# Attention outputs divided in separate buffers for even and odd halves, inverses later, value products in twos, and another order in the middle stage

**Trace summary.** One profiled execution on the slowest core, in us unless ns is written; L12 is line 12 of the kernel. 1 busy time (PEld: TensorE's weight loads), 2 busy tenths in 40 slices (PEclk: granted clock), 3 DMA queues, 4 the chain that ended last, 5 costly groups with the idle time before them and its releaser, 6 DMA issues. The chain is left out here.

```text
span 946.6 us, 12914 instructions
## 1 busy us (share of the span) xinstructions
PE 791.8 (84%) x3682; PEld 386.6 (41%) x3682; DVE 508.8 (54%) x1448; ACT 424.5 (45%) x925; POOL 411.4 (43%) x753
## 2 busy tenths in 40 slices
PE   3848999889889998853695989788479999999995
PEld 2322333323323322223461223222257777777774
DVE  3748777767666765014428768672024444444445
ACT  2422555545545654511131457567314444444442
POOL 0831676425333242212221222342337677777774
PEclk9965999999999999955986799899779999999998
DMA  5485331100110110120076462232100000000001
GB/s 167 150 267 117 80 85 29 44 19 14 42 35 13 42 30 18 28 72 10 0 213 188 127 174 68 73 120 75 56 12 0 0 0 1 0 1 0 0 0 45
DMA packets 52206, 57.09 MB, mean 60 GB/s; under 512 B 13338, under 2 KB 39291, under 8 KB 52142
## 3 DMA queue, kind: packets, MB, share of 16 engines
q1 hardware_dynamic: 52148, 56.42, 21.3%
HBM read 34.70 MB, written 15.40 MB: 53 GB/s over the span
## 5 line engine op out<-in xcount | busy, mean ns | idle before, releaser
L660 ACT ACTIVATE top<-ps 128x512 f32<-128x512 f32 (+3 forms) x384 | 161.3, 497 | 156.5 <-PE ps L608 152.5
L591 PE MATMUL ps<-mid 96*128 96x512 bf16 (+3 forms) x576 | 192.3, 362 | 27.0 <-PEq L230 11.5
L608 PE MATMUL ps<-mid 99*128 99x512 bf16 (+3 forms) x576 | 182.4, 340 | 28.1 <-DMA mid<-top 9.5
L694 DVE CUSTOM_DVE_ANT_0 ps<-ps,keep 128x512 f32<-128x512 f32 (+3 forms) x384 | 183.9, 503 | 28.6 <-PE ps L591 27.4
L1374 PE MATMUL ps<-xp,wp 128*128 128x512 f32 (+1 forms) x600 | 146.9, 394 | 8.3 <-POOL wp L1467 8.3
L628 PE MATMUL ps<-top,mid 128*33 128x512 f32 (+3 forms) x768 | 150.5, 515 | 0.4 <-ACT top L660 0.4
L1374 PEld LDWEIGHTS ps<-xp,wp 128*128 128x128 f32 (+1 forms) x600 | 113.4, 189 | 34.1 <-issue 9.2
L777 POOL TENSOR_SCALAR_AFFINE_SELECT top<-top 128x128 f32<-128x128 f32 x256 | 72.4, 302 | 115.5 <-ACT top L660 110.7
L608 PEld LDWEIGHTS ps<-mid 99*128 99x128 bf16 x576 | 56.0, 100 | 152.6 <-issue 59.5
L698 DVE TENSOR_REDUCE top<-ps 128x1 f32<-128x512 f32 x128 | 88.0, 688 | 49.6 <-PE ps L591 49.6
L660 ACT ACTIVATE mid<-ps 128x512 f32<-128x512 f32 (+1 forms) x192 | 81.5, 493 | 62.2 <-PE ps L608 60.0
(11 more groups left out here) (201 smaller groups left out, 835.2 us busy)
## 6 DMA issues: line engine op xcount, KB each, us to landing
mid<-part_scratch SPq DMA_DIRECT2D x9, 1152.0 KB, 8.9
part_scratch<-top SPq DMA_DIRECT2D x18, 384.0 KB, 5.0
top<-in_w SPq DMA_DIRECT2D x16, 396.0 KB, 4.0
part_scratch<-top SPq DMA_DIRECT2D x18, 256.0 KB, 5.0
top<-inverse_scratch SPq DMA_DIRECT2D x16, 256.0 KB
mid<-part_scratch SPq DMA_DIRECT2D x9, 384.0 KB, 3.9
top<-in_w SPq DMA_DIRECT2D x8, 384.0 KB, 5.5
part_scratch<-top SPq DMA_DIRECT2D x18, 128.0 KB, 5.9
```

The source lines that it names most:

```text
L591: nc.tensor.matmul(ps[:, s_bank(turn), 0:w], queries(pair, m)[0:PARTS, i * P:(i + 1) * P], keys(pair, m)[0:PARTS, c * 512:c * 512 + w], st ...
L608: nc.tensor.matmul(ps[:, ST_BANK + n % AHEAD, 0:w], keys(pair, m)[0:STACK, j * P:(j + 1) * P], queries(pair, m)[0:STACK, q0:q0 + w], start ...
L660: nc.scalar.activation(pr[:, n % RING, 0:w], ps[:, ST_BANK + n % AHEAD, 0:w], ACT.Exp, scale=0.25).then_inc(p_ready, 1)
L694: ins = nc.vector.tensor_tensor_reduce(bank, bank, msk[:, 512 - w:512], -1.0 if low else 1.0, 3e38 if low else -3e38, ALU.add, ALU.min if ...
```

**Timings so far.**

- time, median of 3 runs: 946.36 us (945.02 to 949.48)
- time of the profiled execution: 948.34 us
- span of its profile: 946.6 us
- TensorE (PE) busy: 791.8 us (84%)
- VectorE (DVE) busy: 508.8 us (54%)
- ScalarE (ACT) busy: 424.5 us (45%)
- GpSimd (POOL) busy: 411.4 us (43%)
- granted TensorE clock, mean: 0.907 of full

**Reference program.**

```
xn = layernorm(x)
# layer 0: differential attention, 16 heads of two maps each (16 wide), values 32 wide
a1 = softmax(q1 k1^T * scale + causal);  a2 = softmax(q2 k2^T * scale + causal)
out = (a1 - lam * a2) @ v                      # per head
out = group_norm(out over tokens and head width) * gn_w + gn_b
s = (out * (1 - LAMBDA_INIT)) @ Wo
g = silu(mxfp4(xn) @ mxfp4(weight)^T + bias)
x = x + s * g
xn = layernorm(x)
# layer 1: causal attention, 16 heads of width 16
s = attention(xn) @ Wo + bo
g = silu(experts(xn))                          # 16 experts of 176, top 4 by routing, and a shared one
x = x + s * g
```

**Change tried.**

- The outputs of the second map get two buffers, `n1_odd` and `n1_even`, by the parity of the group. The repeated inverses get one buffer for the odd column half and one for the even, with a semaphore each.
- The reciprocals and their trip to memory for the even half move from the end of the group's last pair to step 3 of the next pair, for the odd half from step 12 to step 20. GpSimd's multiplications and VectorE's combination move one pair later.
- The last output copies are issued inside the attention's block; the last multiplications move out of it.
- Value products are issued in groups of two blocks (in the second attention fours from block 8 on), and the ring of exponentials has 8 places where it had 10.
- In `middle`, the output projection no longer waits for the gate; gating is split in two parts, transposes run two tiles behind, router logits get their own bank and are computed tile by tile, values get four banks, routing comes earlier on VectorE. The ring of split projections has 5 places, not 6.

```diff
-                if f > 0 and (first or c == 1):
-                    sp.wait_ge(combined, 2 * (f - 1) + c + 1)
+                if f > 1 and first:
+                    sp.wait_ge(combined, 2 * (f - 2) + c + 1)
...
                 sp.wait_ge(inv_w, 16 * (2 * f + c + 1))
-                if 2 * f + c > 0:
-                    sp.wait_ge(scaled, 2 * f + c)
+                if f > 0:
+                    sp.wait_ge(scaled, 2 * (f - 1) + c + 1)
+                rd = repeated(c)
...
-                RING = 10
-                VGROUP, LAG = 4, 1
+                RING, LAG = 8, 1
+
+                GROUPS = [(b, b + 2) for b in range(0, 8 if not first else PAIR, 2)]
+                if not first:
+                    GROUPS += [(b, b + 4) for b in range(8, PAIR, 4)]
+                GROUP_AT = {(hi + LAG) % PAIR: (lo, hi) for lo, hi in GROUPS}
...
-                QUANT_PAIR = {0: 0, 1: 1, 2: 2, 3: 3, 6: 4}
+                QUANT_PAIR = {0: 0, 1: 1, 2: 2, 3: 3, 4: 4}
...
-                            if h == 3 and k == 18:
-                                inverted(dve, f, 0)
-                            if h == 0 and f > 0 and k == 12:
-                                inverted(dve, f - 1, 1)
-                            if first and h in (0, 1) and f > 0 and k == 15:
-                                combine(dve, f - 1, h)
+                            if h == 0 and f > 0 and k in (3, 20):
+                                inverted(dve, f - 1, 0 if k == 3 else 1)
+                            if first and h in (1, 2) and f > 0 and k == 15:
+                                combine(dve, f - 1, h - 1)
...
-                            if h in (0, 1) and f > 0 and k == 8:
-                                scale(pool, f - 1, h)
+                            if h in (1, 2) and f > 0 and k == 8:
+                                scale(pool, f - 1, h - 1)
...
-                        scale(pool, LASTF, 0)
...
                             if pair > 0:
                                 outputs(sp, pair - 1, 1)
+                            if f > 0 and h == 0:
+                                inverses(sp, f - 1, 0)
                             if pair + 1 < N:
                                 ahead(pair + 1)
+                            outputs(sp, pair, 0)
                             if f > 0 and h == 0:
                                 inverses(sp, f - 1, 1)
-                            outputs(sp, pair, 0)
-                            if h == 3:
-                                inverses(sp, f, 0)
+                        inverses(sp, LASTF, 0)
+                        outputs(sp, N - 1, 1)
...
-                env["last_outputs0"](sp)
                 sp.dma_start(bia[:, :], env["fb"]).then_inc(ldb, 16)
+                env["last_inverses0"](sp)
...
-                env["last_inverses0"](sp)
...
-                pe.wait_ge(g2_ok, NT)
-                pe.wait_ge(ldw, 64)
-                for t in range(NT + 1):
+                for t in range(NT + 3):
...
-                    if t >= 1:
-                        q = t - 1
+                    if 2 <= t < NT + 2:
+                        q = t - 2
+                        if q < 2:
+                            pe.wait_ge(g2_ok, (4, NT)[q])
...
-                    if EARLY <= u < EARLY + 4:
-                        routing(u - EARLY)
+                    if 1 <= u < 5:
+                        routing(u - 1)
```

More of the change, by code:

```diff
@@ L75, in program @@
     ctx = ExitStack()
-    KEEP, TOP = 37568 // 4, 76288 // 4
+    KEEP, TOP = 39616 // 4, 76288 // 4
     MID = ROOM // 4 - KEEP - TOP
@@ L144, in program @@
         combT = sb("combT", [51, NC, 512], BF16, keep)
+        rd_keep = sb("rd_keep", [P, 512], F32, keep)
         row_stats = sem("row_stats")
@@ L401, in attention @@
             if first:
-                o1, n1 = oT, sb("n1", [P, NC, 512], F32)
-                rd = sb("rd0", [P, 2, 512], F32)
+                o1, n1_odd = oT, sb("n1_odd", [P, NC, 512], F32)
+                rd_odd = [sb(f"rd_odd{m}", [P, 512], F32) for m in range(2)]
+                rd_even = (rd_keep, sb("rd_even", [P, 512], F32))
                 osb_odd = sb("osb_odd", [P, 512], F32)
                 cd = sb("cd0", [P, NC, 2, 32], F32)
-            else:
-                o1, n1 = oT[:, 0:2, :], oT[:, 2, 0:512]
-                rd, osb_odd = oT[:, 2, 512:T], oT[:, 3, 0:512]
+                kept = here[1]
+                n1_even = sb("n1_even", [P, NC, 512], F32)
+            else:
+                o1, n1_odd = oT[:, 0:2, :], oT[:, 2, 0:512]
+                rd_odd, osb_odd = oT[:, 2, 512:T], oT[:, 3, 0:512]
                 cd = oT[:, 3, 512:512 + 128].rearrange("p (c a i) -> p c a i", c=NC, a=2)
-            kept = here[1]
+                kept = here[1]
+                n1_even = sb("n1_even1", [P, 512], F32, here)
+                rd_odd, rd_even = (rd_odd,), (rd_keep,)
             o_evac = sem(f"o_evac{layer}")
             outs = [sem(f"outs{layer}_{c}") for c in range(NC)]
-            inv, inv_w, inv_r, scaled = (sem(f"{n}{layer}") for n in ("inv", "inv_w", "inv_r", "scaled"))
+            inv, inv_w, scaled = (sem(f"{n}{layer}") for n in ("inv", "inv_w", "scaled"))
+            inv_r = [sem(f"inv_r{layer}_{c}") for c in range(NC)]
             combined = sem("combined0") if first else scaled
@@ L419, in attention, with second, repeated @@
             LASTF = N // 4 - 1
+            def second(f):
+                return n1_odd if f % 2 == 1 else n1_even
+            def repeated(c):
+                return rd_odd if c == 1 else rd_even
             def columns(c):
@@ L428, in outputs @@
                 sp.wait_ge(o_evac, o + 1)
-                if f > 0 and (first or c == 1):
-                    sp.wait_ge(combined, 2 * (f - 1) + c + 1)
+                if f > 1 and first:
+                    sp.wait_ge(combined, 2 * (f - 2) + c + 1)
                 src = osb_odd if c == 1 else osb
                 if first:
-                    for m, to in ((0, o1[32 * h:32 * h + 32, f, columns(c)]), (1, n1[32 * h:32 * h + 32, c, :])):
+                    for m, to in ((0, o1[32 * h:32 * h + 32, f, columns(c)]), (1, second(f)[32 * h:32 * h + 32, c, :])):
                         at, row = 64 * m, 16 * (2 * h + m)
@@ L440, in outputs @@
                         at, row = 32 * (m + 2 * half), 16 * (2 * h + m)
-                        to = n1[row:row + 16, :] if half else o1[row:row + 16, f, columns(c)]
+                        to = second(f)[row:row + 16, :] if half else o1[row:row + 16, f, columns(c)]
                         sp.dma_start(to, src[at:at + 16, :]).then_inc(outs[c], 16)
@@ L450, in inverses @@
                 sp.wait_ge(inv_w, 16 * (2 * f + c + 1))
[L451 to L452 removed]
+                if f > 0:
+                    sp.wait_ge(scaled, 2 * (f - 1) + c + 1)
+                rd = repeated(c)
                 if first:
                     for m in range(2):
[L455 to L459 removed]
+                        sp.dma_start(rd[m], rscr[0][f, c, :, m, :].unsqueeze(1).to_broadcast([4, 32, 512])
+                                     ).then_inc(inv_r[c], 16)
+                else:
+                    sp.dma_start(rd[0], rscr[1][f, c].rearrange("h m t -> (h m) t").unsqueeze(1)
+                                 .to_broadcast([8, 16, 512])).then_inc(inv_r[c], 16)
             def inverted(dve, f, c):
@@ L473, in scale @@
                 if not first and c == 1:
-                    nc.gpsimd.tensor_tensor(to, to, n1, ALU.add).then_inc(num_sum, 1)
+                    nc.gpsimd.tensor_tensor(to, to, second(f), ALU.add).then_inc(num_sum, 1)
                     pool.wait_ge(num_sum, f + 1)
-                pool.wait_ge(inv_r, READS * (2 * f + c + 1))
+                pool.wait_ge(inv_r[c], READS * (f + 1))
                 if first:
-                    nc.gpsimd.tensor_tensor(n1[:, c, :], n1[:, c, :], rd[:, 1, :], ALU.mult)
-                    nc.gpsimd.tensor_tensor(to, to, rd[:, 0, :], ALU.mult).then_inc(scaled, 1)
+                    n1, rd = second(f)[:, c, :], repeated(c)
+                    nc.gpsimd.tensor_tensor(n1, n1, rd[1], ALU.mult)
+                    nc.gpsimd.tensor_tensor(to, to, rd[0], ALU.mult).then_inc(scaled, 1)
                 else:
-                    nc.gpsimd.tensor_tensor(to, to, rd, ALU.mult).then_inc(scaled, 1)
+                    nc.gpsimd.tensor_tensor(to, to, repeated(c)[0], ALU.mult).then_inc(scaled, 1)
             def combine(dve, f, c):
@@ L486, in combine @@
                 to = o1[:, f, columns(c)]
-                nc.vector.scalar_tensor_tensor(to, n1[:, c, :], lamv[:, 1:2], to, ALU.mult, ALU.add).then_inc(combined, 1)
+                nc.vector.scalar_tensor_tensor(to, second(f)[:, c, :], lamv[:, 1:2], to, ALU.mult, ALU.add).then_inc(combined, 1)
                 dve.wait_ge(combined, 2 * f + c + 1)
                 nc.vector.bn_stats(st6o[:, f, c, :], to).then_inc(row_stats, 1)
-            def last_outputs(sp):
-                outputs(sp, N - 1, 1)
             def last_inverses(sp):
```

(77 more changed lines are left out.)

6 lines of the change are left out of this document (3 added, 3 removed).

**Outcome.** Run time went down by 4.9%.

The kernel takes 899.84 us (897.61 to 900.19, 4 runs) against 947.09 us before (945.02 to 949.48, 4 runs): ratio 0.9509, 95% interval 0.9485 to 0.9534. The profiled execution took 899.72 us, with a span of 898.0 us.

What follows compares the result with a forecast made beforehand. The first attention stage was taken as bound by TensorE, idling at group handovers. The sum 946.4 - 18 - 5 - 7 - 3 - 3 - 3 + 8 = 915 us became 918 us for other waits, range 902 to 935.

Steps and rivals of the forecast that it cites:

- The mechanism of the handovers: First attention's three handovers: GpSimd's wait for inverses and SyncE's for the single `n1` idle TensorE; 18 us counted of 24.
- its handover: Second attention: its one handover loses its waits through the two buffers and later moments, 5 us.
- the allowance of 8 us for twice as many switches: Value products (float32) against score products (bfloat16): twice as many switches, and a shorter ring, cost 8 us, priced by no row.
- the earlier outputs and inverses: End of the first attention: last outputs and their inverses, both moved into the open, come about 7 us earlier.
- the output projection: Between the attentions: it starts after gating products on VectorE that it needn't wait for; 3 us gained.
- logits and routing: Router logits in idle slots of TensorE, and routing earlier, give 3 us.
- the two terms of 3: The output projection freed from gating products, 3 us, and router logits in idle slots with earlier routing, 3 us.
- The experts: The wait before 692.29 us comes down by 3 us through the same move.
- The last 3 us: The sum of 915 us raised to 918 us, since some of the gain will be met by other waits.
- The rival of the prediction: TensorE nearly full between handovers: some 100 more switches take back 35 us and more, ending near 953 us; slower 0.06.

**Why the prediction was right and wrong.**

**The main cause.** The kernel became 47.2 us faster (48.6 us by the spans), mostly because TensorE no longer stands still where one group of four pairs hands over to the next. The pairs around the three handovers of the first attention took 134.3 us and take 112.3, a gain of 22.0 us; the two pairs of the second attention that have such waits gained 9.4 us. In the first attention there were two waits, each with its own cause: output copies held back by the single buffer, and multiplications on GpSimd that waited for the inverses and held up the next pair's maxima. With a second output buffer and a ring of 8 alone, in the kernel before, the pair that had taken 23.42 us took 18.94, and the kernel 935.6 us against 947.1, although the shorter ring slowed every pair. With the reciprocals, multiplications and SyncE's order at their old places, and all else of the change kept, the other wait came back and the kernel took 912.8 us against 899.8: 5.9 us of it by the end of the first attention, and 7.3 in two pairs of the second. Another 10.6 us came between the attentions, from an earlier start of the middle stage and its new order.

**The mechanism of the handovers was as forecast, its size too small.** The prediction read about 8 us at each of three handovers of the first attention, counted 18 of 24, and 22.0 came. Holding back a quarter of what the rows showed had no row behind it: one wait of 1.34 us at the third handover is all that was left.

**The second attention was mis-sized.** The prediction gave its handover 5 us; 9.4 came. Two waits stood there in the trace before. Timeline of the kernel before:

```profile
601.26 0.35 DVE L467 RECIPROCAL keep<-keep 128x32 f32<-128x32 f32 x1 [5.69 <-DMA keep<-mid]
...
601.92 0.61 PE L591 MATMUL ps<-mid 96*128 96x512 bf16 x1 [4.76 <-DVE mid L694]
...
635.46 0.38 PE L608 MATMUL ps<-mid 99*128 99x512 bf16 x1 [2.26 <-DMA mid<-mid]
```

The prediction named neither of them. The first is the even half's reciprocal at step 18 of the group's last pair, too early for its denominators: with the old moments put back it returned as a wait of 5.29 us. The second is the output copies behind the single buffer: with the second buffer and the shorter ring alone that pair took 16.68 us, not 19.25.

**The step that failed is the allowance of 8 us for twice as many switches** between value products and score products, and for a shorter ring. The sum took the cost as added time. With the groups of two alone, in the kernel before, the kernel took 944.0 us against 947.5: 3.5 us less (ratio 0.9932 to 0.9974), not 8 more. That is an error of some 11 us, the largest of all. The price of a switch was not small. From the starts of the products it is about 0.22 us for each added group, an estimate: 1.3 us for each pair, and 21 us for the 96 groups added in the first attention. But TensorE had been waiting for an estimated 1.4 us in each pair of the kernel before. Four blocks of value products in a row held up the scores that ScalarE needs: its waits for them lasted up to 1.7 us, and up to 1.0 with twos. Twos put the cost where the idle time had been, and a full pair kept its 18.3 to 18.6 us (18.46 with twos). That the two sizes are so close is luck; the prediction had priced neither.

The shorter ring costs nothing with twos: a full pair takes 18.46 us with 10 places and with 8. With fours it does. In the kernel after, fours put back gave 907.8 us, 8.0 us more, of which the last two pairs show 3.5 us (32.8 against 29.3); most of the rest comes from the ring, as fours with 8 places slow a full pair from 18.4 to 18.8 us, and ScalarE then waits 18.1 of 60 us for a free place, where with fours and 10 places it never did. So twos also pay for the memory that the second buffers take.

**Between the attentions** the prediction put 7 us on the earlier outputs and inverses, 3 on the output projection and 3 on logits and routing. By the first output copy of the second attention the kernel was 12.8 us ahead in that stretch, and 10.6 us two pairs later, mostly because pair 1 there ran at a lower clock (see the last section). The parts fell otherwise: the block starts 4.4 us sooner after the first attention, but the last inverses come only 4.0 us sooner, not 7, since from their block's start they took 18.0 us where they had taken 17.6 (their read was issued 0.7 us sooner after that start, and GpSimd had it after 10.0 us, not 9.0); the projection gains another 2.7 us, as forecast; the rest of the stage another 5.7. With the old order of the middle stage put back alone the kernel took 904.65 us, 4.8 us more, which answers to the two terms of 3.

**The experts** gained 3.5 us, forecast 3. The last 3 us that the prediction took off for waits it could not name had nothing behind them. The rival of the prediction, switches that take back 35 us and more and end at 953 us, did not happen. Its price was too high (some 21 us are estimated, not 35), but above all it too counted the price as time, and none of it showed as time in the undisturbed pairs.

**The clock** followed. At the third handover of the kernel before, in the window from 360 to 370 us, TensorE was busy for 6.83 us and had a granted clock of 0.83; after, all windows of 10 us from 90 to 370 us show 1.00. The Trainium skill, "TensorE: Matmul & The Clock Gate", section "What's actually happening", says that the clock is gated to half by how busy TensorE has been recently. The trace agrees: the group of eight value products that follows the wait of 3.16 us took 3.08 us, and such groups take 1.70 to 1.91 us at full clock.

**What to carry to other kernels.**

A loop whose busiest engine is at 97% in most windows can still lose 24 of some 300 us at three rare boundaries: look at the odd periods, not at the mean, and name for each wait the engine whose queue it stands in, since a buffer cures only the wait for that buffer. Put work whose inputs travel by DMA later than its inputs need, by a margin in steps, and never ahead of work that feeds the bound engine in the same queue. A cost added to the bound engine is free as long as it fills time in which that engine waited for the others; read the idle time of undisturbed stretches, from the starts of instructions, before counting it as time. Once it is used up, as it is here at 18.46 us a pair, the next cost will be paid in full.

**What the runs showed of the hardware that was not expected.**

- Small VectorE instructions beside a GpSimd multiplication. Timeline of the kernel after, with GpSimd multiplying from 383.04 to about 385.6 us:

```profile
383.39 1.05 DVE L1100 CAST mid<-mid 1x256 bf16<-1x256 f32 x1 [2.29 <-DMA mid<-in_fb]
...
384.48 1.36 DVE L1101 TENSOR_TENSOR mid<-mid 1x256 f32<-1x256 f32 x1
385.88 0.28 DVE L1102 CAST mid<-mid 1x256 bf16<-1x256 f32 x1
```

  In the kernel before the first two took 0.28 and 0.41 us with GpSimd idle; the third, once GpSimd is done, takes 0.28. The Trainium skill, "SBUF — State Buffer", section "Who interferes with whom", says that a VectorE instruction with two inputs in SBUF contends with a GpSimd instruction that reads it, and that casts can. These rows agree. The two took 1.7 us more than before; the last reciprocal stands behind them in VectorE's queue (it starts at 386.54 us), so this took back part of what the earlier block start had given.
- An added group of float32 value products between bfloat16 score products costs TensorE about 0.22 us, by the estimate above from the starts of products; the busy share, with its modelled ends, shows less than half of it.
- A wait that the change left. Pair 1 of the second attention took 21.72 us in the profile of the kernel after, and 20.05 to 20.34 us in those of the kernel before, of the kernel with the old moments and of the one with the old middle stage. In all four ScalarE's copy of the pair's outputs waits 2.6 to 3.3 us for the output copies of the pair before, and TensorE stands idle behind it. Timeline of the kernel after:

```profile
518.65 0.58 ACT L687 COPY mid<-ps 64x512 f32<-64x512 f32 x1 [2.88 <-DMA keep<-mid]
...
519.78 0.61 PE L624 MATMUL ps<-mid 99*128 99x512 bf16 x1 [3.16 <-ACT mid L677]
```

  Over pair 1 the granted clock was 0.84 in the kernel after and 0.91 to 0.92 in the three others. At these shares the low clock costs an estimated 1.7 us more, which is the difference. There is one profile of each kernel; why the clock came back later in this one stays open.
